# Stored heads loaded ahead of the transposes, a third row buffer, and row sums interleaved on VectorE

### Which function is being tuned?

```python
xn = _layernorm(x)
h_mean = jnp.mean(xn, axis=1)                     # over 4096 tokens
params = h_mean @ omega_proj_w.T + omega_proj_b   # 2016 numbers -> antisymmetric omega (64 x 64)
G = I + omega + 0.5 * omega2 + 1.0 / 6.0 * omega3
lie_out = (xn[:, :, :64] @ G) @ omega_out_w.T + omega_out_b
vq_input = h_mean @ vq_proj_in_w.T + vq_proj_in_b # nearest code by cosine -> vq_contribution
attn = _rmsnorm(xn + omega_mix * lie_out + vq_mix * vq_contribution, norm_w)
ffn = gelu(xn @ (alpha1 * sign(w1)).T + b1) @ (alpha2 * sign(w2)).T + b2   # hidden width 4096
x = x + attn + ffn
```

### What was edited?

The heads of the deferred blocks are loaded by a function of their own, `head_load`; the first two of a tile are issued ahead of the tile's other loads and of the transposes, the other two between later loads. `pring` has three slots for row groups from group 8 on (the third slot moves to `pbx` from group 29 on, so `rowS`, `rev`, `mk` and the scratch of `cb_norm` move elsewhere). Groups 8 to 15 are handled in the ramp, 16 to 23 where 8 to 15 were, and the tables for later groups, table rows and steps of the chain shift. Plain stretches of VectorE before tiles 2 and 3 alternate groups, weight sums and table rows. GpSimd no longer adds groups 8 and up to `acc` in the ramp, in the output units of tiles 0 and 1 and in second products; VectorE does. In second products of tiles 2 to 5 these are 14 groups. GpSimd still adds those of the first products of tiles 4 to 6.

```diff
--- before.py
+++ after.py
@@ -28,21 +28,21 @@
 Z0 = 8
 NP = 8
 
-STAT_1 = (8, 16)
-STAT_PLAIN = {2: (16, 23), 3: (27, 35)}
-STAT_FIRST = {4: {5: 37, 6: 38, 7: 39}, 5: {1: 44, 2: 45, 3: 46, 4: 47, 5: 48, 6: 49, 7: 50},
+STAT_RAMP = {8: 8, 11: 9, 14: 10}
+STAT_0 = 11
+STAT_1 = 16
+STAT_PLAIN = {2: (24, 29), 3: (32, 36)}
+STAT_FIRST = {4: {5: 38, 6: 39, 7: 40}, 5: {1: 44, 2: 45, 3: 46, 4: 47, 5: 48, 6: 49, 7: 50},
               6: {1: 57, 2: 58, 3: 59, 4: 60, 5: 61, 6: 62, 7: 63}}
-STAT_SECOND = {2: {0: 23, 2: 24, 6: 25, 9: 26}, 3: {2: 35, 9: 36}, 4: {0: 40, 2: 41, 8: 42, 10: 43},
+STAT_SECOND = {2: {0: 29, 2: 30, 6: 31}, 3: {2: 36, 9: 37}, 4: {1: 41, 6: 42, 9: 43},
                5: {0: 51, 2: 52, 5: 53, 6: 54, 7: 55, 9: 56}}
-TTR_PLAIN = (0, 8)
 TTR_FIRST = {4: {1: (13, 14), 2: (14, 15), 3: (15, 16), 4: (16, 17)},
-             7: {1: (7, 8), 2: (8, 9), 3: (9, 10), 4: (10, 11), 5: (11, 12), 6: (12, 13), 7: (13, 14)}}
-TTR_SECOND = {3: {0: (8, 9), 1: (9, 10), 5: (10, 11), 6: (11, 12), 7: (12, 13)},
-              6: {3: (0, 1), 5: (1, 2), 6: (2, 3), 7: (3, 5), 9: (5, 7)},
-              7: {0: (14, 16), 1: (16, 17)}}
+             7: {1: (9, 10), 2: (10, 11), 3: (11, 13), 4: (13, 14), 5: (14, 16), 7: (16, 17)}}
+TTR_SECOND = {3: {0: (10, 11), 1: (11, 12), 6: (12, 13)},
+              6: {3: (0, 1), 5: (1, 3), 6: (3, 4), 7: (4, 6), 8: (6, 7), 9: (7, 8), 10: (8, 9)}}
 CHAIN_IN = (4, 7)
-CHAIN_BEHIND = {5: 0, 7: 1, 8: 2, 9: 3, 11: 4}
-CHAIN_AT = {3: 0, 5: 1, 6: 2, 7: 3, 9: 4}
+CHAIN_BEHIND = {4: 0, 7: 1, 9: 2, 11: 3, 12: 4}
+CHAIN_AT = {3: 0, 5: 1, 7: 2, 9: 3, 10: 4}
 
 TR_AT = {4: (0, 1), 5: (2,), 6: (3,)}
 
@@ -249,9 +249,10 @@
     om2 = over(misc, "om2", [64, 64], F32, 3584)
     gt = over(misc, "gt", [64, 64], F32, 3840)
     preb = [over(misc, "preb0", [128, D], F32, 0), pbx]
-    rowS = over(pbx, "rowS", [1, VQN], F32, 0)
-    rev = over(pbx, "rev_s", [1, VQN], F32, 1024)
-    mk = over(pbx, "mk_s", [OD, OD], F32, 2048)
+    rowS = over(am_reg, "rowS", [1, VQN], F32, 6144)
+    rev = over(am_reg, "rev_s", [1, VQN], F32, 7168)
+    mk = over(xhd, "mk_s", [OD, OD], F32, 0)
+    cbq = over(am_reg, "cbq", [128, 64], F32, 4096)
     km1 = over(junk8, "km1", [128, 65], F32, 0)
     km2 = over(junk8, "km2", [2, 65], F32, 288)
     opb_s = over(junk8, "opb_s", [128, 16], F32, 576)
@@ -389,7 +390,9 @@
             return x0last[:, :]
         if 4 <= g < 8:
             return x1buf[:, D * (g - 4): D * (g - 3)]
-        e = g if g < 3 else g % 2
+        e = g if g < 3 else (g - 8) % 3
+        if e == 2 and g >= STAT_PLAIN[2][1]:
+            return pbx[:, :]
         return pring[:, D * e: D * (e + 1)]
 
     def trbank(t, j, hf):
@@ -418,15 +421,15 @@
     def p_landed(g):
         if 3 <= g < 8:
             return ld_q[g - 3], 16
-        return (ld_p[g], 16) if g < 3 else (ld_p[g % 2], 16 * ((g - 8) // 2 + 2))
+        return (ld_p[g], 16) if g < 3 else (ld_p[(g - 8) % 3], 16 * ((g - 8) // 3 + 2))
 
 
     def sync_prog(sy):
         def prep_load(g):
-            if 8 <= g < 10:
+            if 8 <= g < 11:
                 sy.wait_ge(acc_done, 8)
-            elif g >= 10:
-                sy.wait_ge(acc_done, g - 1)
+            elif g >= 11:
+                sy.wait_ge(acc_done, g - 2)
             sy.dma_start(out=pslot(g), in_=x_h[128 * g: 128 * (g + 1), :]).then_inc(p_landed(g)[0], 16)
 
         issued = {"x": 8}
@@ -480,13 +483,16 @@
                 sy.wait_ge(pe_g1, 2)
             sy.dma_start(out=xslot(t, j),
                          in_=x_h[512 * t + 128 * j: 512 * t + 128 * (j + 1), :]).then_inc(ld_x[n % 3], 16)
-            if t < Z0:
-                k = 4 * t + j
+
+        def head_load(t, j):
+            k = 4 * t + j
+            if k >= 2:
+                sy.wait_ge(pe_lie, ZN[((k - 2) // 4, (k - 2) % 4)] + 1)
+            else:
                 sy.wait_ge(st_xh, 16 * Z0)
-                if k >= 2:
-                    sy.wait_ge(pe_lie, ZN[((k - 2) // 4, (k - 2) % 4)] + 1)
-                sy.dma_start(out=xhd[0:64, 128 * (k % 2): 128 * (k % 2 + 1)],
-                             in_=xhs_h[64 * t: 64 * (t + 1), 128 * j: 128 * (j + 1)]).then_inc(ld_xh[k % 2], 16)
+                sy.wait_ge(dve_mb, 2)
+            sy.dma_start(out=xhd[0:64, 128 * (k % 2): 128 * (k % 2 + 1)],
+                         in_=xhs_h[64 * t: 64 * (t + 1), 128 * j: 128 * (j + 1)]).then_inc(ld_xh[k % 2], 16)
 
         issued["op"] = 0
 
@@ -526,12 +532,15 @@
             prep_load(g)
         for i in range(4, 64):
             w_load(i)
-            if i == 50:
-                prep_upto(9)
+            if i == 38:
+                prep_upto(10)
+            if i == 58:
+                prep_upto(11)
         xb_load(2, 0)
         xb_load(2, 1)
+        prep_upto(STAT_1 - 1)
         for u in range(8):
-            prep_upto(STAT_1[0] + u + 1)
+            prep_upto(STAT_1 + u + 2)
             if u < 4:
                 turn(2, u)
                 if u < 2:
@@ -543,19 +552,21 @@
                 sy.dma_start(out=rev[:, :], in_=rev_h[:, :]).then_inc(ld_late, 16)
                 sy.dma_start(out=cbT[:, :], in_=cbT_h[:, :]).then_inc(ld_late, 16)
                 sy.dma_start(out=mk[:, :], in_=mk_h[:, :]).then_inc(ld_late, 16)
-            if t in STAT_PLAIN:
                 for g in range(*STAT_PLAIN[t]):
-                    if t == 3 and g == 32:
-                        op_upto(0, TTR_PLAIN[0] + 1)
-                        for i in range(*TTR_PLAIN):
-                            op_upto(0, i + 1)
-                    prep_upto(g + 1)
+                    prep_upto(g + 2)
+            if t == 3:
+                op_upto(0, 1)
+                prep_upto(34)
+                for i in range(10):
+                    op_upto(0, i + 2)
+                    if i in (1, 3, 5):
+                        prep_upto(35 + i // 2)
             if t >= F0:
                 for p in range(1, NP):
                     if p in TTR_FIRST.get(t, ()):
-                        op_upto(t // 6, TTR_FIRST[t][p][1])
+                        op_upto(t // 6, TTR_FIRST[t][p][1] + 1)
                     if p in STAT_FIRST.get(t, ()):
-                        prep_upto(STAT_FIRST[t][p] + 1)
+                        prep_upto(STAT_FIRST[t][p] + 2)
 
             turn(t + 1, 0)
             xb_load(t + 1, 2)
@@ -563,36 +574,46 @@
             xb_load(t + 1, 3)
             turn(t + 1, 2)
             turn(t + 1, 3)
+            if t == 6:
+                op_upto(1, 1)
             for x in range(11):
                 if x in TTR_SECOND.get(t, ()):
-                    for i in range(*TTR_SECOND[t][x]):
-                        op_upto(t // 6, i + 1)
+                    op_upto(t // 6, TTR_SECOND[t][x][1] + 1)
                 if x in STAT_SECOND.get(t, ()):
-                    prep_upto(STAT_SECOND[t][x] + 1)
-            if t in CHAIN_IN:
-                op_upto(t // 6, NOP - 1)
+                    prep_upto(STAT_SECOND[t][x] + 2)
         for n in range(3):
             ring_load(*blocks_of(Z0)[n])
         for t in range(Z0, NTILE):
             nxt = t < NTILE - 1
             blocks = blocks_of(t)
+            late = t - Z0
             if nxt:
                 xb_load(t + 1, 0)
                 xb_load(t + 1, 1)
+            head_load(late, 0)
+            head_load(late, 1)
             if t > Z0:
                 ring_load(*blocks[2])
             ring_load(*blocks[3])
+            if not nxt:
+                head_load(late, 2)
+            ring_load(*blocks[4])
             if nxt:
                 turn(t + 1, 0)
                 xb_load(t + 1, 2)
                 turn(t + 1, 1)
                 xb_load(t + 1, 3)
-            ring_load(*blocks[4])
-            if nxt:
                 turn(t + 1, 2)
                 turn(t + 1, 3)
-            for n in range(5, 8):
-                ring_load(*blocks[n])
+                ring_load(*blocks[5])
+                head_load(late, 2)
+                ring_load(*blocks[6])
+                head_load(late, 3)
+            else:
+                head_load(late, 3)
+                ring_load(*blocks[5])
+                ring_load(*blocks[6])
+            ring_load(*blocks[7])
             if nxt:
                 ring_load(*blocks_of(t + 1)[0])
                 ring_load(*blocks_of(t + 1)[1])
@@ -691,7 +712,6 @@
         def stat_in_second(t, x):
             if x in STAT_SECOND.get(t, ()):
                 rs(STAT_SECOND[t][x])
-                add_rows(STAT_SECOND[t][x])
 
         g.wait_ge(dve_init, 1)
         g.tensor_tensor(vqs[:, :], konst[0:1, 3:4], konst[0:1, 3:4], ALU.pow)
@@ -717,16 +737,18 @@
         g.dma_start(out=vqb_s[:], in_=vqb_h[:, :]).then_inc(ld_small, 16)
         store_head(0)
         store_head(1)
+        for gg in range(8, STAT_0 + 3):
+            rs(gg)
         for j in range(3):
             store(0, j)
-
+        rs(STAT_0 + 3)
+        rs(STAT_0 + 4)
         for u in range(8):
             if u == 0:
                 store(0, 3)
             if u in (2, 4, 6):
```

(106 more changed lines are left out.)

### What does the profiler show before the change?

The page is one execution under the profiler, slowest core; times in us unless marked ns, Lnnn a source line. Parts: engine busy times, 40 slices in busy tenths (PEclk is TensorE's granted clock), DMA queues, the critical chain, the costliest instruction groups (busy, mean ns, idle before and its releaser), DMA issues.

```text
span 1972.1 us, 32067 instructions; the slowest of 8 cores (1950.4 to 1972.1 us)
## 1 busy us (share of the span) xinstructions
PE 1734.9 (88%) x10447; PEld 1087.9 (55%) x10447; DVE 1270.1 (64%) x1759; ACT 809.7 (41%) x1330; POOL 865.3 (44%) x692
## 2 busy tenths in 40 slices
PE   6999995996995997999798998988989898898887
PEld 4554452442572664849366483755837466393663
DVE  7475657865774557667456665757666676665756
ACT  5872132041260340616136273552725446273551
POOL 5600861620353477800014535445364454635545
PEclk9999997998998898999899898989989999898989
DMA  8674432436332243162413726546274462635524
GB/s 281 196 214 160 118 121 65 113 113 166 114 87 70 76 113 114 55 188 81 139 49 92 144 71 138 116 119 140 55 156 114 123 132 85 136 85 136 113 58 94
DMA packets 126700, 233.62 MB, mean 118 GB/s; under 512 B 69717, under 2 KB 69926, under 8 KB 126538
## 3 DMA queue, kind: packets, MB, share of 16 engines
q1 hardware_dynamic: 102922, 163.79, 29.1%
q0 software_dynamic: 23616, 67.79, 16.1%
HBM read 150.27 MB, written 66.58 MB: 110 GB/s over the span
## 4 chain that ended last, share of the span: by engine, by line
PE 48%; DVE 11%; POOL 10%; DMA 10%; issue 7%; DVEq 7%; ACT 4%; SPq 2%; ACTq 1%; POOLq 0%
PE K L980 23%; PE K L906 13%; PE K L883 5%; DMA pring<-x 3%; DMA xhd<-xhs 3%; POOL pring L684 3%; DVEq L1438 2%; PE K L1180 2%; SPq L470 2%; DMA wreg<-opwz 2%; DVEq L1222 1%; ACT g L1916 1%; POOL acc L687 1%; POOL stt L605 1%; POOL pring L648 1%
## 5 line engine op out<-in xcount | busy, mean ns | idle before, releaser
L1916 ACT ACTIVATE g<-K,b1c_s,alpha 128x256 bf16<-128x256 f32 x768 | 372.1, 567 | 453.7 <-DVE K L1346 334.6
L906 PE MATMUL K<-s2T,g 128*128 128x512 fp8e4 x1792 | 415.4, 388 | 50.6 <-DVE p1s L1487 39.9
L906 PEld LDWEIGHTS K<-s2T,g 128*128 128x128 bf16 x1792 | 178.4, 100 | 263.1 <-issue 71.1
L980 PE MATMUL K<-xn_a,s1T 128*128 128x256 bf16 x2304 | 280.0, 278 | 4.6 <-ACT u3s L1926 4.6
L980 PEld LDWEIGHTS K<-xn_a,s1T 128*128 128x128 fp8e4 x2304 | 254.6, 114 | 16.7 <-issue 7.5
L980 PE MATMUL K<-tb,sa 128*128 128x256 bf16 x1536 | 195.4, 282 | 47.3 <-DVE p1f L1340 47.3
L906 PE MATMUL K<-t,g 128*128 128x512 fp8e4 x896 | 209.9, 389 | 8.7 <-DVE g L1402 5.0
L980 PEld LDWEIGHTS K<-tb,sa 128*128 128x128 fp8e4 x1536 | 153.5, 101 | 73.3 <-issue 52.9
L883 PE MATMUL K<-xn_a,s1T 128*128 128x512 bf16 x768 | 171.1, 379 | 3.3 <-ACT s1T L1813 2.7
L1824 ACT ACTIVATE g<-K,b1c_s,alpha 128x512 bf16<-128x512 f32 x128 | 98.5, 775 | 158.3 <-PE K L883 149.7
L605 POOL TENSOR_TENSOR stt<-ve,konst 128x1 f32<-128x1 f32 x64 | 62.0, 969 | 226.2 <-DVE ve L1227 225.7
(11 more groups left out here) (255 smaller groups left out, 2634.6 us busy)
## 6 DMA issues: line engine op xcount, KB each, us to landing
pring<-x SPq DMA_DIRECT2D x102, 512.0 KB, 4.2
xbr<-x SPq DMA_DIRECT2D x56, 512.0 KB, 5.8
out<-pring POOLq DMA_DIRECT2D x43, 512.0 KB, 5.4
wreg<-w2t SPq DMA_DIRECT2D x32, 512.0 KB, 4.5
wreg<-opwz SPq DMA_DIRECT2D x32, 512.0 KB
acc<-x SPq DMA_DIRECT2D x21, 512.0 KB, 4.8
out<-acc POOLq DMA_DIRECT2D x20, 512.0 KB, 5.4
wreg<-w1t SPq DMA_DIRECT2D x16, 512.0 KB, 7.6
```

The source lines that it names most:

```text
L906: mm = t_.matmul(bank[:, :], left(k), right(k), start=(first and k == 0), stop=(k == 15), skip_group_check=True)
L980: mm = t_.matmul(bank[:, 256 * a: 256 * a + 256], left, right, start=(kind in (1, 2, 5) and a == 0 and c == 0), stop=(c == 3), skip_group_ ...
L1916: ins = s.activation(g0[:, 512 * m + cols_from: 512 * m + cols_from + 256], k[:, 256 * a: 256 * a + 256], AF.Gelu, bias=b1c[:, m: m + 1], ...
```

### What were the times without the change?

| | |
|---|---|
| median of 3 runs | 1972.3 us (1966.82 to 1973.52) |
| profiled execution, its own time | 1973.72 us |
| its span on the slowest core (core 7) | 1972.1 us |
| TensorE busy | 1734.9 us (88%), mean granted clock 0.938 |
| VectorE busy | 1270.1 us (64%) |
| ScalarE busy | 809.7 us (41%) |
| GpSimd busy | 865.3 us (44%) |
| GpSimd, scaling a row group (L684) | 43 times, 125.5 us, 2920 ns each |
| GpSimd, adding it to `acc` (L687) | 43 times, 105.3 us, 2448 ns each |
| loads of x into `pring` | 102 of 512 KB, median 4.2 us from issue to landing |

### What did the forecast say?

The prediction took the kernel to be bound, where the change acts, by what TensorE (busy 1735 of 1972 us) waits for. Its terms, 48 + 35 + 15 - 8 = 90 us, gave 1882 us, range 1850 to 1922 us.

### Faster or slower?

Faster: a run takes 6.7% less time than it did.

Before, the median is 1972.1 us (1966.82 to 1973.52, four runs); after, it is 1839.1 us over three runs (1836.77, 1839.05, 1842.75). The ratio is 0.9332, with a 95% interval of 0.9304 to 0.9361.

The account below looks back on a forecast made before the run.

Parts of the forecast that it names:

- I count 8 x 6 = 48 us: Tiles 8 to 15: issuing head loads ahead of two transposes removes TensorE's waits and low clock, less 2 to 3 us per tile.
- I count 35 us: Before second products of tiles 2 and 3: p1s waits of 39.9 us shrink through moved groups, third buffer and interleaved table sums.
- The second products there are also held by VectorE, so I count 15 us: Waits for vqc_s (20.7 us) and obrows (12.1 us) shrink by 15 us, as their loads and sums are issued earlier.
- 18 us, of which perhaps 8 us reach TensorE: Second products: 14 row-group additions on VectorE, about 1.28 us each, cost 18 us there, perhaps 8 us of it for TensorE.

### Why was the prediction wrong?

The forecast was 1882 us with 1850 to 1922 us; the kernel takes 1839.1 us. The direction and three of the mechanisms were right; one term, the waits in the second products of tiles 4 and 7, was sized at a third of what it gave (15 us for 47 us), and one, the additions on VectorE, had the wrong sign.

The main cause of the outcome is the order of SyncE's one queue of loads: by the runs that put it back, about 75 (36 + 39) of the 133 us gained. SyncE loads the heads (the stored first 64 columns of deferred blocks), the row groups (128 rows of x each, for the mean), and the table rows and `obrows` (weights for the chain that makes the matrix `Mb`). Before, loads that were needed at the start of a second product were issued behind the transposes of the next tile: the heads in tiles 8 to 15, row groups in tile 4, table rows in tile 7. VectorE or TensorE waited for them, and whatever stood behind them in the queue or in VectorE's program came late too. With SyncE's loop over tiles 8 to 15 in its old order, the heads' loads behind the transposes, the changed kernel takes 1875.4 us, 36 us more. With two buffers instead of three, the 14 additions on GpSimd and the chain placed late, and the tables of tiles 4 and 7 put back as well, it takes 1902.6 us against 1863.4 us with the changed tables, 39 us more, and the stretches of the two tiles come to within 1 us of the kernel before (141.3 and 122.4 us against 142.0 and 122.6 us). There `obrows` is again issued behind four row groups, and VectorE again waits 9.3 us for a row group and 14.7 us for a table row. That it isn't the place of VectorE's own work is shown for tile 4: with its table alone put back, and three buffers, VectorE waits for no load and the stretch is only 3 us longer. For tile 7 it is read from these waits.

Point by point:

- "I count 8 x 6 = 48 us" for the heads: the mechanism was right and the size off, 35 to 36 us. The forecast took per tile 7 us of waiting and 2 us of low clock, less 2 to 3 us that waits on VectorE would take back. Over tiles 8 to 15 (medians over the cores) the waits for the head were 53.0 us; TensorE's busy time fell from 795.1 to 784.5 us, 1.3 us a tile; and the waits for `p1f` and `u2f`, results that VectorE has to copy or sum first, rose from 37.6 to 63.9 us, 3.3 us a tile. All three were off the same way. In tile 11 the wait of 7.6 us and the 2.1 us of low clock (5.72 to 3.62 us) went, as said. TensorE's waits in the second product of tile 11, first of the kernel before:

```profile
PE K L1091 <- DMA xhd<-xhs: 7.6, 1, 7.6
PE K L980 <- DVE p1f L1340: 4.9, 1, 4.9
```

and after:

```profile
PE K L1003 <- DVE p1f L1361: 6.1, 1, 6.1
PE K L929 <- DVE u2f L1460: 2.9, 1, 2.9
PE K L929 <- DVE g L1423: 0.7, 1, 0.7
```

That is 4.9 us before and 9.7 us after on VectorE.
- "I count 35 us" for the waits before the second products of tiles 2 and 3: the number was right, in part by luck. The start of tile 2's moved by 15.0 us and the stretch to tile 3's by 21.3 us, 36 us in all, and that is after TensorE lost about 10 us in the ramp, for which the term had nothing (the second store of tile 0's output is issued at 198.5 us against 188.4 us, medians over the cores). With two buffers instead of three the waits for `p1s` (VectorE's first copy in a second product) stayed away, but 9.5 us of the 36 us came back (5.1 and 4.4 us), so the third buffer, which the forecast named among the reasons, isn't what removed the waits and is worth about a quarter of the term; that the interleaving and the fewer groups did it is read from the traces and wasn't undone on the chip.
- "The second products there are also held by VectorE, so I count 15 us" for the waits on `vqc_s` and `obrows`, steps of the chain that makes `Mb`: this is the step that failed. The second products of tiles 4 and 7 became 30.3 and 16.8 us shorter, 47 us, and putting back their two tables, with the buffers, the additions and the chain put back already, brought 39 us back. The 32.8 us of waits in the trace were cut by half for a VectorE that was thought busy; but it was busy for only 36.0 of 82.1 us and 31.5 of 65.1 us there, and stood 8.8 us for a row group and 13.9 us for a table row. The holder was the queue, and the change cleared it. The term also left out the low clock, which the forecast had counted for the heads: of the 47 us, 34 us are time in which TensorE stood and 12.5 us are busy time (111.8 to 99.3 us in the two; medians over the cores), with a granted clock of 0.79 in tile 4's second product before and 1.00 after.
- "18 us, of which perhaps 8 us reach TensorE" for the 14 additions on VectorE: the wrong sign. With them put back on GpSimd the changed kernel takes 1847.6 us, 8.5 us more, and in the kernel before, moving its 16 such additions to VectorE and nothing else makes it 12 us faster (1962.4 against 1974.2 us). GpSimd's two passes take 2920 + 2448 ns per group, VectorE's one 1.28 us. That the longer hold on a buffer, and on the queue of loads behind it, is the reason fits VectorE's waits for loads in tile 5's second product of that kernel (15.2 to 7.6 us), but wasn't shown apart; in the changed kernel VectorE waits for no load there either way, and the reason for its 8.5 us, which by their time alone aren't clear of noise, stays open.
- Tile 5's second product, 57.5 to 47.2 us, had no term of its own. With two buffers it is 54.5 us, so here the third buffer is most of it; the forecast had it only as a help in tiles 2 and 3.

The sum by what was measured, if the parts add: heads 35, tables of tiles 4 and 7 with the third buffer, the additions and the chain 62 (median spans 1894.1 us against 1831.9 us), and the 32 us that are left (1961.3 - 1894.1 - 35.3) for the changes in the ramp and the stretches before tiles 2 and 3, which weren't undone. The last is a remainder and not a measurement. That is 129 us of median span, against a forecast of 90.

### What carries over to other kernels?

Read the issuing engine's timeline before sizing a wait: where one engine issues all loads in order, a load that is needed early and stands behind transposes or behind a wait for a buffer delays all that follows it, and a wait deep in a chain (12.1 us for `obrows`) can be the same fault as one at its start. Before halving a gain because the next engine "is busy too", look at what that engine itself waits for. Putting back one of several faults in such a queue shows little (6 us for the chain; 3 us in its stretch for tile 4's table, which cost 27 us there once buffers, additions and chain were put back too), because the rest still hides it. And where a wait ends, look at the clock too: 10.6 us in tiles 8 to 15 and 12.5 us in the second products of tiles 4 and 7 were products that had run slower behind a wait.

### What did the runs show of the hardware?

Some of what the early heads gave was taken back by VectorE passes that became longer, not by more of them. In tiles 8 to 15 VectorE runs the same 734 instructions in all, and is busy for 613.3 us after against 590.5 us before and also 590.5 us with the heads' loads put back (medians over the cores). Two instructions of each tile make the whole difference. After (us busy, mean ns):

```profile
L1406 DVE TENSOR_TENSOR g<-g 128x2048 bf16<-128x2048 bf16 x8 | 27.6, 3454 | 0.6
L1404 DVE TENSOR_TENSOR sum<-g 128x2048 bf16<-128x2048 bf16 x8 | 18.9, 2364 | 0.0
```

and before:

```profile
L1385 DVE TENSOR_TENSOR g<-g 128x2048 bf16<-128x2048 bf16 x8 | 11.8, 1473 | 0.6
L1383 DVE TENSOR_TENSOR sum<-g 128x2048 bf16<-128x2048 bf16 x8 | 9.8, 1224 | 27.5 <-PE K L906 27.5
```

The timeline after, tile 11 (start, us, engine, line, operation, idle before and releaser):

```profile
1324.91 2.36 POOL L669 TENSOR_TENSOR pring<-pring,pbx 128x1024 f32<-128x1024 f32 x1 [1.59 <-DVE pbx L1637]
1325.82 2.53 DVE L1404 TENSOR_TENSOR sum<-g 128x2048 bf16<-128x2048 bf16 x1
...
1328.42 3.49 DVE L1406 TENSOR_TENSOR g<-g 128x2048 bf16<-128x2048 bf16 x1
1328.46 2.36 POOL L661 TENSOR_TENSOR pring<-pring,b_rep 128x1024 f32<-128x1024 f32 x1
...
1333.43 3.61 PE L929 MATMUL K<-s2T,g 128*128 128x512 fp8e4 x16 [2.87 <-DVE u2f L1460]
```

The same two VectorE instructions in the same tile of the kernel before, where TensorE's wait for the head had moved them to a time in which GpSimd had no pass:

```profile
1449.38 1.22 DVE L1383 TENSOR_TENSOR sum<-g 128x2048 bf16<-128x2048 bf16 x1 [4.22 <-PE K L906]
1450.68 1.23 DVE L1385 TENSOR_TENSOR g<-g 128x2048 bf16<-128x2048 bf16 x1
```

They took 1.22 and 1.23 us there. After, the first took 2.53 us and ended 1.08 us behind GpSimd's pass (1324.91 + 2.36 = 1327.27 us, against 1328.35 us), and the second took 3.49 us and ended 1.09 us behind the next one (1330.82 us, against 1331.91 us): each seems to have begun when GpSimd's ended. TensorE then waited 2.87 us. The Trainium skill, SBUF — State Buffer, section "Who interferes with whom", says that a VectorE instruction with two inputs in SBUF contends with a GpSimd instruction that reads SBUF, and that the later of the two is blocked until the other has finished; the two rows agree, but for VectorE's second start, which is recorded 0.04 us ahead of GpSimd's (spans of GpSimd are rough).

SyncE's rows show that an issue whose wait isn't met holds all later ones: the four row groups of tile 4 took 46.9 us to issue, and `obrows` was issued 0.1 us behind them (592.12 + 46.88 = 639.00 us, against 639.09 us). The Trainium skill, Perfetto Trace Analysis, section "DMA Instruction — HWDGE (DVE, Sync)", has the sequencer wait for its semaphores ahead of an issue and free for the next instruction only when that issue is done; the trace agrees.
